# Turning the rows and the softmax probabilities of a gated attention block by DMA transposes instead of on TensorE

### Which function is being tuned?

```python
# x (4, 512, 512) f32, ctx (4, 64, 128); H = 16 heads, K = 128, R = 64, HID = 1408
xn = layernorm(x)
q_hk  = (xn @ Wq.T).reshape(b, s, H, K)
q_big = einsum('bshk,hkq->bshq', q_hk, w_kc_q)
kv_rope = kv_c * cos + rotate_half(kv_c) * sin
q_r = einsum('bshq,hqr->bhsr', q_big, W_qr)
k_r = einsum('bld,hdr->bhlr', kv_rope, W_kr)
attn = softmax(einsum('bhsr,bhlr->bhsl', q_r, k_r))      # 16 heads x 64 keys for each row
ctx_c = einsum('bhsl,bld->bhsd', attn, kv_rope)
out = einsum('bhsd,hkd->bshk', ctx_c, w_kc_kv).reshape(b, s, H * K) @ Wo.T
x = x + tanh(g_xattn) * out
xn = layernorm(x)
gate = silu(xn @ Wg.T)        # W = (wq - 128) * scale, wq int32 in 0..63
up = xn @ Wu.T
x = x + tanh(g_ffn) * ((gate * up) @ Wd.T)
```

### Which lines change?

TensorE makes no transposes any more. ScalarE makes the first fp16 part of the rows and of the probabilities in SBUF before they are turned, GpSimd subtracts to get the second part, and SP issues DMA transposes from SBUF to SBUF: one of 128x1024 fp16 (both parts) for each tile of rows, two of 128x1024 fp16 (a part each) for each tile of probabilities. They stand in SP's program between the loads of the weight pieces. The factor 4096 on the probabilities moves into the inverted sums. The last tile's product with V is made inside the first feed-forward batch, after its second pair of gate and up; the product with V has two PSUM banks in turn; the pieces' work is given to other periods; some buffers move. Rows of the feed-forward part go through the same two row buffers.

```diff
 PIECES = 3 * PPW
 
-PIECES_OF_PERIOD = ((0, 1), (), (2, 3), (4, 5))
+PIECES_OF_PERIOD = ((0, 1), (2, 3), (4, 5), ())
 
...
-        xn2 = [spare[:, i * D:(i + 1) * D] for i in range(TPB)]
+        p_rows = [spare[:, m * HL:(m + 1) * HL].bitcast(FP16) for m in range(2)]
+        x_rows = [x_parts[:, m * 2 * D:(m + 1) * 2 * D] for m in range(2)]
...
-        pt_ps = psum[:, 2048:3072]
-        out_ps = psum[:, 3072:3584]
-        xt_ps = psum[:, 3584:4096]
-
-        def rows_ps(t):
-
-            return out_ps if isinstance(t, int) and t == 1 else xt_ps
+        warm_ps = psum[:, 2048:2560]
+
+        def out_ps(t):
+            return psum[:, 3072 + (t % 2) * 512:3072 + (t % 2) * 512 + D]
...
-            for g in range(1, B):
+            def load_batch(g):
                 sp.wait_ge(g_filled, 4 * g + 4)
                 sp.dma_start(x_res[:, TPB * g:TPB * g + TPB], x_d[:, TPB * g:TPB * g + TPB]).then_inc(x_loaded[g], 16)
...
-            def load_piece(m, r, wait=True):
+            def transpose_rows(n):
+
+                m = n % 2
+                sp.wait_ge(x_lo_ready, n + 1)
+                if n < NT:
+                    if n >= 2:
+                        sp.wait_ge(scores_ready, n - 1)
+                    dst = xt[:, m].rearrange("p s c t -> p (s c) t")
+                else:
+                    i = n % TPB
+                    if n >= NT + TPB:
+                        sp.wait_ge(up_filled, (n - NT) // TPB * JCH)
+                    dst = x2t[:, :, :, i * P:(i + 1) * P].rearrange("p s c t -> p (s c) t")
+                sp.dma_start_transpose(dst, x_rows[m]).then_inc(xt_loaded[m], 16)
+
+            def transpose_probabilities(t):
+
+                m = t % 2
+                for s, ready in ((0, p_hi_ready), (1, p_lo_ready)):
+                    sp.wait_ge(ready, t + 1)
+                    if s == 0 and t >= 2:
+                        sp.wait_ge(attn_ready, t - 1)
+                    sp.dma_start_transpose(pt[:, m, s], p_rows[m][:, s * HL:(s + 1) * HL]).then_inc(pt_loaded[m], 16)
+
+            def load_piece(n, wait=True):
+                m, r = n // PPW, n % PPW
                 if wait:
 
-                    sp.wait_ge(piece_cast, m * PPW + r - 1)
-                    sp.wait_ge(piece_maxed, m * PPW + r - 1)
+                    sp.wait_ge(piece_cast, n - 1)
+                    sp.wait_ge(piece_maxed, n - 1)
                 sp.dma_start(staged(r), piece_source(m, r)).then_inc(piece_loaded[r % 2], 16)
 
-            load_piece(0, 0, wait=False)
-            load_piece(0, 1, wait=False)
-            with sp.Fori(0, 2) as m:
-                for r in range(2, PPW):
-                    load_piece(m, r)
-                for r in range(2):
-                    load_piece(m + 1, r)
-            for r in range(2, PPW):
-                load_piece(2, r)
+            load_batch(1)
+            transpose_rows(0)
+            transpose_rows(1)
+            load_batch(2)
+            load_batch(3)
+            load_piece(0, wait=False)
+            load_piece(1, wait=False)
+            for t in range(NT):
+                if t >= 1:
+                    transpose_probabilities(t - 1)
+                if t < NT - 2:
+                    transpose_rows(t + 2)
+                else:
+                    for i in range(2):
+                        transpose_rows(NT + 2 * (t - NT + 2) + i)
+                if t >= TPB:
+                    for r in PIECES_OF_PERIOD[t % TPB]:
+                        n = (t // TPB - 1) * PPW + r + 2
+                        if n < PIECES:
+                            load_piece(n)
+            transpose_probabilities(NT - 1)
...
-            with sp.Fori(0, B - 1) as b:
-                for i in range(TPB):
+            for b in range(B - 1):
+                for i in range(3):
+                    transpose_rows(NT + (b + 1) * TPB + i)
+                store(b, 0)
+                transpose_rows(NT + (b + 1) * TPB + 3)
+                for i in range(1, TPB):
                     store(b, i)
             for i in range(TPB - 1):
...
+            def second_part_of_rows(n, m):
+
+                pool.wait_ge(x_hi_ready, n + 1)
+                nc.gpsimd.tensor_tensor(x_rows[m][:, D:2 * D], xn[m], x_rows[m][:, 0:D], ALU.subtract) \
+                    .then_inc(x_lo_ready, 1)
+
+            def second_part_of_probabilities(i, m):
+
+                pool.wait_ge(p_hi_ready, i + 1)
+                nc.gpsimd.tensor_tensor(p_rows[m][:, HL:2 * HL], ex[m], p_rows[m][:, 0:HL], ALU.subtract) \
+                    .then_inc(p_lo_ready, 1)
+
...
-
+                second_part_of_probabilities(i, m)
+
+            second_part_of_rows(0, 0)
+            second_part_of_rows(1, 1)
+
+            second_part_of_rows(2, 0)
...
+            second_part_of_probabilities(0, 0)
             for k in range(1, TPB):
+                second_part_of_rows(k + 2, k % 2)
                 probabilities(k, k % 2)
-            with pool.Fori(1, B) as g:
+            with pool.Fori(1, B - 1) as g:
                 for k in range(TPB):
+                    second_part_of_rows(g * TPB + k + 2, k % 2)
                     probabilities(g * TPB + k, k % 2)
...
-            def first_part_of_rows(t, k):
-
-                act.wait_ge(xt_filled, t + 1)
-                nc.scalar.activation(xt[:, k % 2, 0].rearrange("p c t -> p (c t)"), rows_ps(t), ACT.Copy) \
-                    .then_inc(xt_hi_ready, 1)
-
+            def rows(n, t, m, fresh=False):
+
+                if not fresh:
+                    act.wait_ge(x_lo_ready, n - 1)
+                normalise(xn[m], t).then_inc(xn_ready, 1)
+                if not fresh:
+                    act.wait_ge(xt_loaded[m], 16 * (n // 2) if isinstance(n, int) else 8 * (n - m))
+                act.wait_ge(xn_ready, n + 1)
+                nc.scalar.activation(x_rows[m][:, 0:D], xn[m], ACT.Copy).then_inc(x_hi_ready, 1)
 
             act.wait_ge(g_scales_ready, 1)
...
+                    t = (h - H + 6) // 2
+                    rows(t, t, t, fresh=True)
+
+            def first_part_of_probabilities(i, m):
+                act.wait_ge(probs_ready, i + 1)
+                if isinstance(i, int) and i == 0:
+                    act.wait_ge(half_probs_ready, 1)
+                if not isinstance(i, int) or i >= 2:
+                    act.wait_ge(pt_loaded[m], 32 * (i // 2) if isinstance(i, int) else 16 * (i - m))
+                nc.scalar.activation(p_rows[m][:, 0:HL], ex[m], ACT.Copy).then_inc(p_hi_ready, 1)
+
+            def attention_period(i, k, scores, probs, ln_count=None, pieces=None):
+
+                if probs:
+                    first_part_of_probabilities(i - 1, (k + 1) % 2)
                 if scores:
-
-                    first_part_of_rows(i + 1, k + 1)
-                    if isinstance(i, int) and i < 2:
-                        normalise(xn[k % 2], i + 2).then_inc(xn_ready, 1)
-                if probs:
-
-                    act.wait_ge(pt_filled, i)
-                    nc.scalar.activation(pt[:, (k + 1) % 2, 0].rearrange("p q t -> p (q t)"), pt_ps, ACT.Copy,
-                                         scale=P_SCALE).then_inc(pt_hi_ready, 1)
-                if scores and (not isinstance(i, int) or i >= 2):
                     if k == 2 and ln_count is not None:
                         act.wait_ge(ln_ready, ln_count)
-
-
-                    normalise(xn[k % 2], (i + 2) % NT).then_inc(xn_ready, 1)
+                    if isinstance(i, int) and i >= NT - 2:
+                        for n in (2 * i - NT + 4, 2 * i - NT + 5):
+                            rows(n, n - NT, n % 2)
+                    else:
+                        rows(i + 2, i + 2, k % 2)
...
 
-            def second_part_of_rows(i, k):
-
-                dve.wait_ge(xt_hi_ready, i + 1)
-                nc.vector.tensor_tensor(xt[:, k % 2, 1].rearrange("p c t -> p (c t)"), rows_ps(i),
-                                        xt[:, k % 2, 0].rearrange("p c t -> p (c t)"),
-                                        ALU.subtract).then_inc(xt_lo_ready, 1)
-
...
-            def transpose_rows(dst, src):
-                for c in range(DCH):
-                    last = nc.tensor.transpose(dst[:, c * P:(c + 1) * P], src[:, c * P:(c + 1) * P], ident[:, :])
-                return last
-
-
             for h in range(H):
-                if h == H - 1:
-                    pe.wait_ge(ident_ready, 1)
-                    pe.wait_ge(xn_ready, 2)
-                    pe.wait_ge(g_lo_ready, H - 3)
-                    for t in range(2):
-                        transpose_rows(rows_ps(t), xn[t]).then_inc(xt_filled, 1)
...
+            def attention_of(t, k, b):
+
+                m = k % 2
+                pair_loaded(pt_loaded, t, m, 32)
+                if not isinstance(t, int) or t >= 2:
+                    pe.wait_ge(x1_ready, t - 1)
+                for q in range(PAIRS):
+                    for sx, sy in ((0, 0), (0, 1), (1, 0)):
```

(168 more changed lines are left out.)

213 lines of the change are left out of this document (69 added, 144 removed).

### What does the profiler show before the change?

One profiled execution on the slowest core, in us unless ns is written; L12 is line 12 of the kernel. 1 busy time (PEld: TensorE's weight loads), 2 busy tenths in 40 slices (PEclk: granted clock), 3 DMA queues, 4 the chain that ended last, 5 costly groups with the idle time before them and its releaser, 6 DMA issues.

```text
span 521.2 us, 6878 instructions
## 1 busy us (share of the span) xinstructions
PE 507.0 (97%) x2550; PEld 262.1 (50%) x2550; DVE 322.4 (62%) x530; ACT 212.6 (41%) x269; POOL 32.8 (6%) x28
## 2 busy tenths in 40 slices
PE   8979999999999999999997999999999999999997
PEld 5624487545555555555562445444454445444444
DVE  1766899897699888988887444334453334334433
ACT  3577967432425442643461345114430444013410
POOL 0000000112111111211110000000000000000000
PEclk9999999999999999999998999999999999999999
DMA  8992032400021320122100000110001000110001
GB/s 267 420 388 101 23 130 91 162 1 0 2 80 29 114 78 2 60 80 82 27 33 3 1 1 1 40 40 0 0 5 56 20 0 0 40 42 0 1 20 62
DMA packets 10246, 32.62 MB, mean 63 GB/s; under 512 B 1904, under 2 KB 2416, under 8 KB 8816
## 3 DMA queue, kind: packets, MB, share of 16 engines
q1 hardware_dynamic: 9936, 32.16, 17.0%
q10 hardware_dynamic: 288, 0.16, 0.1%
HBM read 28.13 MB, written 4.19 MB: 62 GB/s over the span
## 4 chain that ended last, share of the span: by engine, by line
PE 82%; DVE 7%; ACT 4%; DMA 3%; issue 2%; SPq 1%; POOL 0%; DVEq 0%; ACTq 0%
PE psum L1283 30%; PE psum L1255 16%; PE psum L1304 15%; PE psum L1233 14%; DVE g_region L855 3%; DMA v_region<-in_wo 3%; PE psum L1245 3%; PE psum L1175 3%; ACT g_region L510 2%; PE psum L1131 1%; DVE v_region L743 1%; PE psum L1225 1%; ACT v_region L532 1%; PE psum L1107 1%; DVE x_stats L837 0%
## 5 line engine op out<-in xcount | busy, mean ns | idle before, releaser
L1283 PE MATMUL psum<-work,g_region 128*128 128x512 f16 x704 | 154.3, 382 | 2.1 <-issue 2.1
L1283 PEld LDWEIGHTS psum<-work,g_region 128*128 128x128 f16 x704 | 69.2, 98 | 86.7 <-issue 4.8
L1255 PE MATMUL psum<-v_region,work 128*128 (+1 forms) x384 | 85.5, 379 | 0.9 <-DVE x_res L930 0.9
L1233 PE MATMUL psum<-g_region,work 128*128 (+1 forms) x360 | 80.1, 379 | 0.0
L1304 PE MATMUL psum<-g_region,v_region 128*128 128x512 f16 (+1 forms) x374 | 76.7, 366 | 0.0
L1043 DVE SCALAR_TENSOR_TENSOR work<-psum,su,work 128x512 f32<-128x512 f32 x44 | 33.0, 751 | 59.8 <-PE psum L1283 59.8
L650 ACT ACTIVATE v_region<-work 128x512 f16<-128x512 f32 x44 | 27.7, 630 | 77.8 <-DVE work L1043 77.8
L1255 PEld LDWEIGHTS psum<-v_region,work 128*128 128x128 f16 x384 | 37.5, 98 | 43.1 <-issue 1.4
L647 ACT ACTIVATE work<-psum,sg 128x512 f32<-128x512 f32 x44 | 30.0, 681 | 66.0 <-PE psum L1283 66.0
L1304 PEld LDWEIGHTS psum<-g_region,v_region 128*128 128x128 f16 x374 | 36.6, 98 | 39.0
L1233 PEld LDWEIGHTS psum<-g_region,work 128*128 128x128 f16 x360 | 35.2, 98 | 39.1
(11 more groups left out here) (118 smaller groups left out, 461.0 us busy)
## 6 DMA issues: line engine op xcount, KB each, us to landing
work<-in_wffn SPq DMA_DIRECT2D x15, 512.0 KB, 3.7
x_res<-in_wq SPq DMA_DIRECT2D x4, 1024.0 KB, 16.1
out<-work SPq DMA_DIRECT2D x15, 256.0 KB, 2.0
g_region<-in_wkcq SPq DMA_DIRECT2D x4, 768.0 KB, 15.9
v_region<-in_wo SPq DMA_DIRECT2D x3, 1024.0 KB, 15.5
x_res<-in_x SPq DMA_DIRECT2D x3, 1024.0 KB, 4.7
g_region<-in_wqr SPq DMA_DIRECT2D x4, 384.0 KB, 14.4
g_region<-in_wkckv SPq DMA_DIRECT2D x1, 1024.0 KB, 7.4
```

Of the source, the lines that this page charges most:

```text
L1233: last = nc.tensor.matmul(scores_ps(k)[:, n * 512:(n + 1) * 512], xt[:, m, sx, c, :], g_at(sy, c, b, n), start=c == 0 and sx + sy == 0, st ...
L1255: last = nc.tensor.matmul(out_ps, pt[:, k % 2, sx, q, :], v_at(q, sy, bb), start=q == 0 and sx + sy == 0, stop=q == PAIRS - 1 and sx == 1)
L1283: done = nc.tensor.matmul(ps, columns(w, m, c * HID + j * P, P), x2t[:, sx, c, :], start=c == 0 and (sx, w) == parts[0], stop=c == DCH - 1 ...
```

### How long did it take before?

| what | value |
|---|---|
| median of three runs | 521.92 us |
| the profiled execution, its own time | 522.95 us |
| its span | 521.2 us |
| TensorE matmuls busy | 507.0 us (97%) |
| VectorE busy | 322.4 us (62%) |
| ScalarE busy | 212.6 us (41%) |
| GpSimd busy | 32.8 us (6%) |
| mean granted clock of TensorE | 0.997 of 2.4 GHz |

### What did the forecast say?

TensorE, busy for 97% of the span, was taken to bound the kernel: 521.9 us less 28.4 of transposes, less 3 of waiting between stages, plus 12 of added waits gave 503 us, range 490 to 528.

### Faster or slower?

Slower: a run takes 2.3% more time than it did.

The changed kernel takes 534.44 us (median of four runs, 531.80 to 535.96) against 521.77 us before. The ratio is 1.023, 95% interval 1.018 to 1.028. The profiled execution took 531.80 us and spans 530.0 us. My forecast was 503 us. A ratio leaves out runs more than 1.5% above the fastest of their kernel; in this document that is one run of 523.07 us, so the ratio of 0.987 given with its median of 518.39 us lies under 518.39 / 521.94 = 0.993.

The account below looks back on a forecast made before the run.

Parts of the forecast that it names:

- What leaves TensorE: Attention and feed-forward: 16 tiles of probabilities at 0.87 us and 33 turns of rows at 0.44 us leave TensorE, 28.4 us.
- The feed-forward part gains 7 us: Feed-forward part: it should gain its 7 us in full, its transposes lying under the down product.
- The added waits, put at 12 us: Attention: 1 to 3 us in about half the last three batches' periods, 2 to 4 us at first tiles; 12 us.
- Pieces ahead of the transposes: Attention queue: 8 us suffice for transposes unless two pieces stand ahead; VectorE's maxima release pieces just ahead of them.
- rival of a full queue: Attention: transposes holding the queue about 4 us each make periods about 15 us, not 11.7; near 550 us; slower overall 0.24.
- The end of the attention: Between the stages: 3 us less waiting allowed.
- The way to the slow side: Attention: three transposes of about 4 us plus 1.5 pieces fill the queue; kernel near 550 us; chance of slower overall 0.24.

### Why was the prediction wrong?

The main cause: in the changed kernel ScalarE's casts of the feed-forward weight pieces stand ahead of the softmax exponential in its program, so the exponential waits for the pieces' loads. With the casts alone put back behind the exponential, as before the change, the kernel took 518.4 us instead of 534.4 (before: 521.8). With SP's piece loads also put behind the next transposes of probabilities it took 514.0 us, and with one product moved ahead of TensorE's wait for the weight flag 509.2 us. Of the 31 us between the forecast of 503 us and the measured 534.4, the casts are thus 16 by the medians, SP's order another 4 and the end of the attention 3 to 5; the last 6 were not removed by any run.

- **What leaves TensorE: right.** The forecast took 28.4 us of transposes off a chain that was TensorE's alone. They left it: scores and products with V follow each other at 5.18 us in the changed trace where nothing waits.
- **The feed-forward part gains 7 us: near in size, in part by luck.** From its first matmul to the end it took 521.2 - 282.96 = 238.2 us before, and 530.0 - 293.43 = 236.6 after, with a product with V of 5.3 us moved into it: 231.3, or 6.9 less. The forecast's 7 us were four turns of a batch's rows (1.75 us each). The first of them lay ahead of this part in the kernel before, so three, or 5.2 us, are in the 6.9; the other 1.7 us is that its first matmuls before ran at a lower clock (25 of them took 7.25 us) and after did not (31 took 6.85), which the forecast did not have.
- **The added waits, put at 12 us: wrong, the step that failed.** The forecast had the second part of a tile's probabilities ready 12.8 us after its scores, with 8 us left for the transposes, and allowed 1 to 3 us of waiting in half of the later periods. TensorE waited 25.4 us for transposed rows and probabilities, about 35 us in the stage with the wait for the flag below, and 8 us more went where its matmuls ran at a lower clock after the holes. For tile 5, the second of the second batch, the second part was ready at 155.2, or 17.5 us after its scores ended (137.7). I had added up the lengths of the operations and not read the new order of ScalarE's program, in which the casts had moved ahead of the exponential: they sat idle 30.2 us for pieces, and VectorE 40.2 us for exponentials, 17.3 of which is the exponentials' own length.
- **Pieces ahead of the transposes: seen, but under-sized.** The forecast named VectorE's maxima and the pieces ahead of the transposes as what would eat the slack, and took the harm for the time of two pieces in the queue. (Its rival of a full queue was added up low as well: three transposes of 4 us and 1.5 pieces of 3.7 us are 17.6 us by their times to landing, not 15.) It was SP itself that stood: its load waits for maxima that VectorE reaches after row sums, residual, statistics and a normalisation, and the finished first part of tile 5 waited from 153.0 to 161.6 us to be issued. This order alone is not the cause: with only the loads moved the kernel took 540.7 us, since later loads make later casts with the exponential still behind them.
- **The end of the attention: missed.** The forecast gave 3 us back there. TensorE instead waited 9.3 us for the flag that says how large the feed-forward weights are, ahead of a product that did not need it. With casts and loads reordered as above, moving that product ahead of the wait took 514.0 to 509.2 us (each against its own runs of before: ratio 0.985 and 0.976); from the first scores to the end the traces give 2.9 us of that. TensorE then still waited 4.9 us, 4.5 of them after the flag was written, for nothing that the trace shows. The flag is late by GpSimd's pause of 6 us before its reduction over partitions; in the kernel before GpSimd was idle for 9 us ahead of the operand and started the reduction within 0.2 us of it. No run took the pause out. The page "GPSIMD Engine Reference" of the Trainium skill, section "Instruction dispatch", says that the first call to a freshly loaded routine pays about 6 us without an instruction to be seen; the pause of 5.97 us in the trace agrees.
- **The way to the slow side: the right direction by another way.** The forecast's rival was a queue filled by slow transposes, 550 us. They land in 3.1 to 3.9 us and are not the main limit: left as they are, with casts and loads reordered, they allowed 514.0 us, and with each replaced by a plain move of the same bytes the changed kernel took 535.6 us. The page "Advanced Engine Details and Errata" of the Trainium skill, section "X-Bar Transpose (TRN2)", says that transposing DMAs are as fast as regular ones; by the time to landing, 3.1 us against 3.1 for the rows, the traces agree. For the probabilities it was 3.9 us against 3.2, and by the time for which the 16 DMA engines are held they do not agree: 1.5 us for a transpose against 0.8 for the plain move. The forecast's estimate of 2 to 3 us was low by about one microsecond, for plain moves of this form too.

Still open: why, with both orders changed, TensorE waits 2.9 us for the probabilities of tile 9 and 2.1 us at the scores of tile 2, where the row transpose is issued behind 3 MB of loads; neither was tried by itself. The change also gave the pieces to other periods. The second period of a batch, whose tiles (5, 9 and 13) are those with the long waits, had no pieces before and has two now. The reordered kernels keep the new periods and lose most of the waits, so the new periods alone do not make them; whether the old periods alone would have done as much as the reordering was not tried.

### What carries over to other kernels?

When the busiest engine of a stage loses work, its period shrinks and every wait beside it is tested anew: read the new program of each in-order engine line by line, and ask of each instruction that waits for a transfer or a slow engine what stands behind it. Here the weight casts belonged behind the exponential that feeds the bottleneck, and the wait for a flag behind the work that did not need it. Two such orders can hide each other: casts moved alone gained 16 us, loads moved alone lost 6, and both together gained 20.

### What was not expected of the hardware?

- A plain move of 128x1024 fp16 between buffers in SBUF, in runs of 256 bytes, lands in 3.1 to 3.2 us, near a transpose of the same bytes (3.1 to 3.9), while a store of 256 KB to HBM lands in 2.0 us. The 3.9 us changed sides with the order in SP's program: it was the probabilities' with the piece loads ahead of them, and the rows' with the loads moved ahead of those (probabilities then 3.1).
- A transpose holds the DMA engines about twice as long as a plain move with the same time to landing. The q1 queue's share rises from 17.0% of 521.2 us to 34.9% of 530.0 for 64 transposes, (185.0 - 88.6) / 64 = 1.5 us each; with plain moves it is 26.3% of 533.2, (140.2 - 88.6) / 64 = 0.8 us each.
- SP is busy 1.24 us to issue a transpose, 0.47 us for the plain move and 0.33 us for a load of a piece.
- After waits of 6.6 to 9.3 us TensorE's next 24 matmuls took 6.8 to 7.6 us instead of 5.34, so that each hole cost 1.5 to 2.2 us more than itself. The granted clock was 0.50 in the first 4 us after three of the four waits and 0.59 after the fourth. With waits of 2.1 to 3.7 us this came in some cases (24 matmuls in 7.04 us) and not in others (5.35).
- Before the attention stage the granted clock also differed between executions of kernels that are alike up to there: over 34 to 41 us it was 1.00 in the changed kernel and with the loads alone moved, and 0.64 with both orders changed; the same 24 matmuls took 5.37 us in the first two and 8.24 us in the last.
